# Alignment stage: following the warping path by register loads from per-row tables, with the forward wave written out row by row

**Trace summary.** How to read it: one execution, slowest core, us unless ns; L and a number is a source line. 1 busy time by engine, 2 the same in 40 slices (tenths; PEclk the granted TensorE clock), 3 DMA queues, 4 the chain that set the end, 5 groups by cost and what they waited for, 6 DMA issues and landing times. The chain is left out here.

```text
span 2929.9 us, 41463 instructions
## 1 busy us (share of the span) xinstructions
PE 1961.9 (67%) x12717; PEld 1411.5 (48%) x12717; DVE 1313.8 (45%) x4233; ACT 792.1 (27%) x2275; POOL 718.0 (25%) x1265
## 2 busy tenths in 40 slices
PE   4974999869968788886275400000369994998696
PEld 3334999734544344445165200000359994454696
DVE  2664111155655766663613566766521113365211
ACT  2521111105733466662010200000011111375132
POOL 0220222114520022220032455122012220354021
PEclk8985999968988899997588755555579997699698
DMA  4113999610002322211076200000169994000496
GB/s 137 29 29 128 364 326 325 230 46 8 14 10 70 93 44 48 43 27 54 22 270 217 39 0 0 0 10 7 58 232 337 326 324 134 2 16 20 158 347 209
DMA packets 247217, 348.38 MB, mean 119 GB/s; under 512 B 35843, under 2 KB 199076, under 8 KB 246405
## 3 DMA queue, kind: packets, MB, share of 16 engines
q1 hardware_dynamic: 227973, 309.11, 32.5%
q0 software_dynamic: 18784, 36.08, 3.6%
q10 hardware_dynamic: 320, 1.44, 0.3%
HBM read 289.32 MB, written 46.53 MB: 115 GB/s over the span
## 5 line engine op out<-in xcount | busy, mean ns | idle before, releaser
L1065 PEld LDWEIGHTS banks<-e_xt,w 128*128 128x128 f32 x3488 | 415.7, 195 | 7.5 <-issue 1.7
L1065 PE MATMUL banks<-e_xt,w 128*128 128x128 f32 x3488 | 416.3, 278 | 1.4 <-DMA w<-in_L_ffn_w_dram 1.4
L1078 PE MATMUL banks<-w,XN 128*128 128x256 f32 x1744 | 398.6, 381 | 0.0
L1078 PEld LDWEIGHTS banks<-w,XN 128*128 128x128 f32 x1744 | 324.2, 191 | 39.8
L2270 PE MATMUL banks<-t_CRP,XT 128*128 128x256 bf16 x48 | 8.7, 308 | 418.0 <-DMA XT<-dtw_path 418.0
L1117 ACT ACTIVATE XN<-banks 128x512 f32<-128x512 f32 x180 | 107.6, 598 | 659.1 <-PE banks L1065 659.1
L1038 POOL DMA_INDIRECT expert_results<-XN,dest x121 | 119.1, 984 | 592.5 <-DVE XN L1156 485.6
L1898 DVE TENSOR_REDUCE s_part_max<-banks 128x1 f32<-128x512 f32 (+1 forms) x320 | 190.8, 634 | 103.3 <-PE banks L1834 58.0
L1034 POOL DMA_INDIRECT XN<-expert_rows,source x121 | 117.6, 972 | 391.3 <-POOLq L761 221.8
L2270 PEld LDWEIGHTS banks<-t_CRP,XT 128*128 128x128 bf16 x48 | 5.2, 110 | 420.1 <-DMA XT<-dtw_path 418.9
L1939 ACT ACTIVATE s_PT<-banks 128x512 f32<-128x512 f32 (+3 forms) x384 | 174.0, 491 | 122.5 <-PE banks L1857 103.7
(11 more groups left out here) (420 smaller groups left out, 3754.9 us busy)
## 6 DMA issues: line engine op xcount, KB each, us to landing
w<-in_L_ffn_w_dram SPq DMA_DIRECT2D x156, 1024.0 KB, 7.4
w<-in_L_ffn_W_dram SPq DMA_DIRECT2D x38, 1024.0 KB, 7.9
w<-in_L_ffn_w_dram SPq DMA_DIRECT2D x48, 512.0 KB, 4.3
expert_rows<-XN SPq DMA_DIRECT2D x5, 2048.0 KB, 8.2
XN<-expert_results SPq DMA_DIRECT2D x16, 512.0 KB, 6.5
XT<-expert_results SPq DMA_DIRECT2D x12, 512.0 KB, 8.1
s_QS<-q_parts SPq DMA_DIRECT2D x96, 64.0 KB, 3.0
s_KS<-k_parts SPq DMA_DIRECT2D x96, 64.0 KB, 3.1
```

The costliest lines, as they stand in the source:

```text
L1065: ins = nc.tensor.matmul(ps[:, H_OUT + par * 2 + f // 4, f % 4 * P:(f % 4 + 1) * P], w1[:, u, k, f * P:(f + 1) * P], xt[:, par, k, :], sta ...
L1078: ins = nc.tensor.matmul(ps[:, Y_OUT[par], 0:D], hT[:, par, f, :], w2[:, u, f, :], start=(f == 0), stop=(f == fc - 1))
```

**Starting point.**

| | us |
|---|---|
| median of three runs | 2925.76 |
| profiled execution, its own time | 2931.68 |
| its span in the profile | 2929.9 |
| PE busy | 1961.9 (67%) |
| DVE busy | 1313.8 (45%) |
| ACT busy | 792.1 (27%) |
| POOL busy | 718.0 (25%) |
| PE idle ahead of its product with the path (L2270) | 418.0 |
| POOL's clear of CD ahead of the waves (L2370) | 9.5 |

**Computes.**

```python
def _dtw_cost(D):                       # D: 154 x 1024 euclidean distances
    row0 = jnp.cumsum(D[0])
    def row_step(prev_row, d_row):
        first = d_row[0] + prev_row[0]
        def col_step(left, inp):
            d_ij, up, diag = inp
            r = d_ij + jnp.minimum(jnp.minimum(up, left), diag)
            return (r, r)
        ...

def _backtrack(R, T1, T2):              # from the last cell to the first
    def step(carry, _):
        i, j, done = carry
        cd = jnp.where((i > 0) & (j > 0), R[jnp.maximum(i - 1, 0), jnp.maximum(j - 1, 0)], BIG)
        cu = jnp.where(i > 0, R[jnp.maximum(i - 1, 0), j], BIG)
        cl = jnp.where(j > 0, R[i, jnp.maximum(j - 1, 0)], BIG)
        choice = jnp.argmin(jnp.stack([cd, cu, cl]))
        ni = jnp.where(choice <= 1, i - 1, i)
        nj = jnp.where((choice == 0) | (choice == 2), j - 1, j)
        ...

def _align_one(small, large):
    R = _dtw_cost(_pairwise_euclidean(small, large))
    i_idx, j_idx, valid = _backtrack(R, T_small, T_large)
    contrib = small[i_idx] * valid[:, None].astype(small.dtype)
    return jnp.zeros((T_large, d), dtype=small.dtype).at[j_idx].add(contrib)
```

**Patch.**

- The two forward-wave loops become straight code with constant addresses. There are 169 steps instead of 176.
- GpSimd's differences go to a ring of 32 steps, two halves beside each other. ScalarE takes their signs, eight steps at a time, as bf16. The signs, not the membership, go through memory and come back by row, in six groups, while the wave goes on.
- The backward wave, the three full passes of VectorE ahead of it and GpSimd's 169 copies go. In their place VectorE makes from the signs of each row a table of 1025 entries, in three blocks: entered at column j, the row hands over the column at which the row above is entered. Then ScalarE, for the first batch entry, and GpSimd, for the second, walk the 154 rows from the last to the first: a copy of one column into `HC` records the entry column, and a register load from the row's table gives the next.
- From the entry columns VectorE makes the membership of each row by a comparison and one reversed scan over 1024 columns.
- GpSimd's clear of CD is cut in five and waits until VectorE has scaled the context (`cst`).

```diff
+                def chase(eng, copy, b):
+                    eng.wait_ge(table_made, at(table_made, 1))
+                    copy(HC[:, b, L - 1:L], column[:, S:S + 1])
+                    e = eng.value_load(to_column[2][32 * b + TAIL - 1:32 * b + TAIL, S:S + 1])
+                    for l in reversed(range(L - 1)):
+                        ins = copy(HC[:, b, l:l + 1], column[:, bass.ds(e, 1)])
+                        if l == P:
+                            ins.then_inc(tail_chased, 1)
+                        if l == P - 1:
+                            eng.wait_ge(table_made, at(table_made, 2 + b))
+                        if l >= P:
+                            e = eng.value_load(to_column[2][32 * b + l - P:32 * b + l - P + 1, bass.ds(e, 1)])
+                        elif l:
+                            e = eng.value_load(to_column[b][l:l + 1, bass.ds(e, 1)])
+                    ins.then_inc(chased, 1)
...
-                        for g, (s0, s1) in enumerate(steps_of):
-                            dve.wait_ge(skewed[g], at(skewed[g], 32))
-                            with dve.Fori(0, (s1 - s0) // 8) as t:
...
+                        def row(s, q, prev):
+                            dve.wait_ge(row_free, at(row_free, s + 1))
+                            nc.vector.tensor_tensor(M[:, q, :], R[:, prev, 0:W], R[:, prev, 1:W + 1], ALU.min)
+                            nc.vector.stream_shuffle(R[:, q, 0:1], R[:, prev, W:W + 1], down).then_inc(dve_step, 1)
+                            dve.wait_ge(dve_step, at(dve_step, step.next()))
+                            nc.vector.tensor_tensor_scan(R[:, q, 1:W + 1], M[:, q, :],
+                                                         CD[:, s, :],
+                                                         R[:, q, 0:1], ALU.min, ALU.add).then_inc(row_made, 1)
+                            dve.wait_ge(row_made, at(row_made, s + 1))
...
+                            nc.vector.tensor_scalar(left[i][:, 0:S].rearrange("p (k w) -> p k w", w=W), signs[i][:, :, 0, :], 0.0, None, ALU.is_lt)
+                            nc.vector.scalar_tensor_tensor(by_chunk, signs[i][:, :, 1, :], 0.0, column[0:rows, 0:S].rearrange("p (k w) -> p k w", w=W),
+                                                           ALU.is_gt, ALU.add).then_inc(dve_step, 1)
+                            dve.wait_ge(dve_step, at(dve_step, step.next()))
+                            nc.vector.scalar_tensor_tensor(by_chunk, signs[i][:, :, 0, :], 0.0, by_chunk, ALU.is_ge, ALU.mult).then_inc(dve_step, 1)
+                            dve.wait_ge(dve_step, at(dve_step, step.next()))
+                            nc.vector.tensor_tensor_scan(to_column[i][:, 1:S + 1], left[i][:, 0:S], V[0:rows, :], 0.0, ALU.mult, ALU.add).then_inc(table_made, 1)
...
+                        def members(i, rows, entries, to, done):
+                            lo, hi = rows
+                            nc.vector.tensor_tensor(own_row[lo:hi, 0:hi - lo], entries, ident[lo:hi, lo:hi], ALU.mult).then_inc(dve_step, 1)
...
+                            nc.vector.reduce_sum(ec[lo:hi, 0:1], own_row[lo:hi, 0:hi - lo], axis=AX_X).then_inc(dve_step, 1)
...
+                            nc.vector.tensor_scalar(V[lo:hi, :], column[lo:hi, 1:S + 1], ec[lo:hi, 0:1], None, ALU.is_equal).then_inc(dve_step, 1)
...
+                            ins = nc.vector.tensor_tensor_scan(to[:, ::-1], left[i][lo:hi, 1:S + 1][:, ::-1], V[lo:hi, :][:, ::-1], 0.0, ALU.mult, ALU.max)
...
-                        nc.gpsimd.memset(CD[:, :, :], 0.0).then_inc(cleared, 1)
-                        pool.wait_ge(cleared, at(cleared, 1))
+                        pool.wait_ge(cst, at(cst, 1))
+                        for s0, s1 in steps_of:
+                            nc.gpsimd.memset(CD[:, s0:s1, :], 0.0).then_inc(cleared, 1)
+                        pool.wait_ge(cleared, at(cleared, 5))
```

More of the change, by code:

```diff
@@ L108, in shape_constants @@
     out["dtw_start"] = start.reshape(B * 32, -1)
-    end = np.zeros((B, 32, S // 16), f)
-    end[:, 16, -1] = 1
-    out["dtw_end"] = end.reshape(B * 32, -1)[:, ::-1]
+    out["dtw_column"] = np.broadcast_to(np.arange(S + 1, dtype=f), (P, S + 1)).copy()
     def rope(freq, pos):
@@ L170, in build @@
     norms = semaphore("norms")
-    path_stored = [semaphore(f"path_stored{i}") for i in range(5)]
+    signs_stored = [semaphore(f"signs_stored{i}") for i in range(6)]
+    signs_by_row = [semaphore(f"signs_by_row{i}") for i in range(2)]
+    sign_made = semaphore("sign_made")
+    table_made = semaphore("table_made")
+    tail_chased = semaphore("tail_chased")
+    chased = semaphore("chased")
+    member_made = semaphore("member_made")
+    column_in = semaphore("column_in")
+    tail_cleared = semaphore("tail_cleared")
     pe_out = semaphore("pe_out")
@@ L2186, in alignment @@
             down = [max(l - 1, 0) for l in range(32)]
-            up = [min(l + 1, 31) for l in range(32)]
             rows_of = [(0, 32), (32, 64), (64, 96), (96, P), (P, L)]
@@ L2219, in alignment @@
                 path, path_tail = halves[:, 0:T], halves[0:3 * TAIL, T:2 * T]
-                tiles = [(b, r, n) for r in range(2) for b in range(B) for n in range(2)]
+                column = XT[:, :, :].rearrange("p k t -> p (k t)")[:, T + B * D // 2:T + B * D // 2 + S + 1]
+                by_row = XN[:, :, :].rearrange("p c d -> p (c d)").bitcast(BF16)
+                signs = [by_row[0:rows, i * 2 * S:(i + 1) * 2 * S].rearrange("p (k i w) -> p k i w", k=NC, i=2) for i, rows in ((0, P), (1, P), (2, 32 + TAIL))]
+                left = [flat_cost[0:rows, i * (S + 1):(i + 1) * (S + 1)] for i, rows in ((0, P), (1, P), (2, 32 + TAIL))]
+                to_column = [flat_cost[0:rows, i * (S + 1):(i + 1) * (S + 1)].bitcast(I32) for i, rows in ((3, P), (4, P), (5, 32 + TAIL))]
+                V = flat_cost[:, 6 * (S + 1):6 * (S + 1) + S]
+                HC = flat_cost[:, 7200:7200 + B * L].rearrange("p (b l) -> p b l", b=B)
+                own_row = flat_cost[:, 7600:7600 + P]
+                ec = flat_cost[:, 7800:7804]
+                tail_members = flat_cost[0:32 + TAIL, 8000:8000 + S // 2].bitcast(BF16)
+                tiles = [(b, r, n) for r in range(2) for b in range(B) for n in range(2)]
+                def chase(eng, copy, b):
[13 more added lines that the diff above has]
+                    ins.then_inc(chased, 1)
                 with nc.Block() as block:
@@ L2250, in _ @@
                             fetch(g)
+                        nc.scalar.copy(by_row[0:32, 4 * S:6 * S].rearrange("p (i n) -> p i n", n=512),
+                                       ones[0:32, :].unsqueeze(1).broadcast_to([32, 4, 512])).then_inc(tail_cleared, 1)
+                        for s0, s1 in sections:
+                            for l in range(s0, s1, 8):
+                                act.wait_ge(row_free, at(row_free, 3 + l + 8))
+                                nc.scalar.activation(SG[:, l:l + 8, :, :].rearrange("p s i w -> p (s i w)"),
+                                                     ND[:, l % 32:l % 32 + 8, :, :].rearrange("p s i w -> p (s i w)"),
+                                                     ACT.Sign).then_inc(sign_made, 1)
+                        act.wait_ge(row_free, at(row_free, 3 + NSTEP))
+                        nc.scalar.activation(SG[:, NSTEP - 1, :, :].rearrange("p i w -> p (i w)"),
+                                             ND[:, 8, :, :].rearrange("p i w -> p (i w)"), ACT.Sign).then_inc(sign_made, 1)
+                        chase(act, nc.scalar.copy, 0)
                     @block.tensor
@@ L2262, in _ @@
                             ins.then_inc(pe_out, 1)
[L2264 removed]
+                        pe.wait_ge(path_in, at(path_in, 16 * (3 + 6)))
                         for c in range(NT):
                             b = c // TPB
+                            if c % TPB == 0:
+                                pe.wait_ge(member_made, at(member_made, 2 + b))
                             if c >= 8:
@@ L2287, in _ @@
                             sp.dma_start(CTP[i * TAIL:(i + 1) * TAIL, :, :], tails[:, i, :, :]).then_inc(path_in, 16)
[L2288 to L2291, removed]
+                        sp.wait_ge(pe_out, at(pe_out, 8))
+                        sp.dma_start(column, a["dtw_column"]).then_inc(column_in, 16)
+                        sp.wait_ge(tail_cleared, at(tail_cleared, 1))
+                        for g, ((s0, s1), (lo, hi)) in enumerate(zip(sign_steps, sign_rows)):
+                            sp.wait_ge(sign_made, at(sign_made, -(-s1 // 8)))
                             for b in range(B):
-                                sp.dma_start(path_by_step[b, :, s0:s1, :], member_of[32 * b + 1:32 * b + 1 + NC, s0:s1, :]).then_inc(path_stored[g], 16)
-                            sp.wait_ge(path_stored[g], at(path_stored[g], 32))
```

(104 more changed lines are left out.)

54 lines of the change are left out of this document (11 added, 43 removed).

**Estimate beforehand.** It took a chain of small VectorE steps, with TensorE idle, as the bound. Removing 267 us and adding 121.5 us nets 145 us off, giving 2780 us, 8 times in 10 between 2735 and 2840 us.

**After the run.** The edit saved 5.3% of the run time.

The changed kernel takes 2773.2 us, median of four runs (2768.5 to 2774.2), beside 2927.46 us for the kernel before, now the median of four: a ratio of 0.947, with a 95% interval of 0.945 to 0.949. That is 154.3 us less. The profiled executions have spans of 2929.9 and 2766.7 us, 163.2 us apart.

The account below looks back on a forecast made before the run.

Parts of the forecast that it names:

- nearly every microsecond of this chain: Where the change acts: small VectorE steps bound the kernel while TensorE idles 418 us, so chain savings shorten the whole time.
- The forward wave: Forward wave, 169 us for 176 steps: seven steps fewer save 7 us, loop turns and computed addresses 4 us.
- the walk: After the forward wave: 153 dependent steps of load, address arithmetic and copy, 0.72 us each, adding 110 us.
- what the loop turns and computed addresses cost I put at 4 us: Forward wave: dropping loop turns and computed addresses was claimed to save 4 us.
- Its feared way to the other side: Walk: load waits for preceding copy or is far slower on GpSimd; step 1.8 us, time about 2945 us; slower 0.04.
- The start: Before the forward wave: context scaling falls from 9.8 to about 1 us once GpSimd's clear waits; about 6 us off.
- The way of the last signs to rows: After the forward wave: last differences and signs add 1.5 us; the way through memory stays as long, 5.1 us.
- the first table: Before the walks can start: three passes of 1024 columns and a scan, adding 6 us.
- the membership: After the walk: one membership, adding 4 us.
- The other two tables: During the walk: both remaining tables hide under its first 26 steps, adding nothing.
- an allowance for TensorE's clock in the stage after: Stage after: TensorE's clock may differ a little after shorter idle time; counted in the range only, no size given.

**Why the prediction came out right.**

- **Main cause.** Between the forward wave and TensorE's product the path took 256.1 us (three passes, a backward wave of 169 steps of 1.33 us, memory) and takes 141.4 us after (memory, one table, 153 steps of a walk, one membership). These 114.7 us are three quarters of the stage's 153.3 us. Of them 61.7 us come with straight code alone (256.1 less 194.4 us, with both waves written out and no walk), and 53.0 us are what tables, walk and membership save beyond that. The prediction said that nearly every microsecond of this chain is one of the whole time; TensorE's idle time ahead of its product fell from 418.0 to 270.2 us, and the time by 154.3 us. It forecast 145 us less.
- **Two errors in the sum cancelled, and that is luck.** The prediction was not right in every step. The forward wave was put at 11 us less and came out 32.8 us less; the walk was put at 110 us and took 126.0 us. The sum of 145.5 us is 8 us off the stage's 153.3; with the first error alone it would have been 24 us off, with the second alone 14 us.
- **The step that failed on the forward wave** was the term "what the loop turns and computed addresses cost I put at 4 us". With only the forward wave written out, all 176 steps kept, the kernel took 2898.91 us and the kernel before beside it 2924.87 us: 26 us, at 0.81 us a step instead of 0.96. In the loop's step the address of the scan costs 0.11 us of gap (0.15 us with it, 0.04 us without), the gap behind the scan is 0.09 us longer, and one step in eight, at the loop's turn, takes 1.2 to 1.3 us instead of 0.91. The scan, about 0.10 us longer in straight code (447 ns in the mean instead of 346), takes back part of this.
- **The step that failed on the walk** was its size, 0.72 us a step. Steady steps are 0.76 us on ScalarE and 0.80 us on GpSimd, 0.82 us in GpSimd's mean. The prediction added the load (280 ns), the arithmetic and the issue; it left out two bound checks of 18 ns and the gap behind each of the six sequencer instructions of a step, which together are busy for some 0.58 us of GpSimd's 0.80. A few steps, about one in fifteen, are 0.3 us longer on both engines (in the trace a gap of 0.91 us instead of 0.62), which makes the mean 0.82 us; their cause was not looked into. With the copy reading a constant column, so that the entry columns are not recorded, the step fell to 0.67 us and the kernel to 2748.94 us: the copy's arithmetic is in the chain.
- **Its feared way to the other side did not come.** That was a step of 1.8 us, and 2945 us in all, if a load had to wait for the copy ahead of it to retire or were far slower on GpSimd. A load does not wait for the copy ahead of it to retire. GpSimd's copies are held up to 2.09 us while VectorE makes tables, and come out in bunches (four in 2.92 us), yet GpSimd's 25 loads from the first table run from 1799.8 to 1819.4 us, 0.82 us each, no slower than the rest:

```profile
1802.00 2.29 DVE L2388 TENSOR_TENSOR_SCAN t_CD<-t_CD 128x1024 int32<-128x1024 f32 x1
1802.18 2.92 POOL L2240 COPY t_CD<-XT 128x1 f32 x4 [0.17 <-issue]
...
L2246 POOLq TENSOR_LOAD <-t_CD x25: 283/292/320, 1799.8 to 1819.4; - x25
```

  A register load on GpSimd takes 0.29 us, on ScalarE 0.28 us. The Trainium skill, "DMA: Bandwidth & Descriptors", section "Latency and other measured facts", gives a tensor_load a floor of about 600 ns; the trace does not agree: the load's own record is 0.28 to 0.30 us, and a whole step with all its arithmetic 0.76 to 0.82 us.
- **The other terms held.** The start came 6.5 us sooner (said: 6). The way of the last signs to rows took 6.1 us (said: 6.6), the first table 5.4 us (said: 6), the membership 3.9 us (said: 4). The other two tables were done at 1809.8 us, while the first 26 rows of the walk went on until 1819 us, so they hid as was said.
- **How much is the walk, how much straight code.** With both waves written out and no walk the kernel took 2837.76 us, 87 us less than the kernel before. The changed kernel is 64.6 us below that, of which 53.0 us lie between the forward wave and the product (194.4 us there, 141.4 us here). Counted in this order the greater part of the gain needed no new method, only straight code. The walk beats a straight backward wave not by the step (0.82 us against 0.97 us, 153 against 169) alone, which is 37 us; 26 us of passes fall away as well, while tables, memory and membership add 15.4 us where 4.9 us stood.
- **Open.** Of the loop's cost, the computed wait values were not tried alone: that the gap behind the scan comes from the 40 ns of arithmetic in it is read from the trace. The range had an allowance for TensorE's clock in the stage after; no run here separates such an effect from the few us by which that stage differs between executions.

**What to carry to other kernels.**

In a chain of instructions of 0.1 to 0.4 us each, count the gaps before the instructions. In the forward loop a computed address and a computed wait value cost about 0.1 us each where their arithmetic followed a wait, a little less than the smallest instruction (0.14 us), and nothing where it ran while the engine was still busy. So try straight code, or move that arithmetic ahead of the wait (which was not tried here), before a new method. A walk by register loads, each of which needs the value of the one before, costs about 0.8 us a step here and is priced by summing everything that the sequencer does in a step, bound checks and gaps too. It leaves VectorE free, but it gains only where the wave it replaces has longer steps or needs passes of its own.

**What the runs showed of the hardware.**

- **The scan and GpSimd.** A scan of 64 columns on 64 partitions takes 342 ns alone and up to 465 ns beside GpSimd's second subtraction of as many; with that subtraction left out it took 342 to 345 ns in all 169 steps. In the kernel before the two overlap too, but GpSimd starts some 0.07 to 0.1 us ahead of the scan, and the scan keeps its 346 ns. One such subtraction, whose scan starts at 1702.44 us and takes 0.34 us:

```profile
1702.34 0.28 POOL L2392 TENSOR_TENSOR t_CC<-t_R 64x64 f32 x1
```

  In the timeline of the changed kernel, two neighbouring steps show what a few hundredths of a us change:

```profile
1741.96 0.44 DVE L2364 TENSOR_TENSOR_SCAN t_R<-t_M,t_R,t_CD 64x64 f32<-64x64 f32 x1
1741.97 0.28 POOL L2444 TENSOR_TENSOR t_ND<-t_R 64x64 f32<-64x64 f32 x1
...
1742.76 0.34 DVE L2364 TENSOR_TENSOR_SCAN t_R<-t_M,t_R,t_CD 64x64 f32<-64x64 f32 x1
1742.82 0.37 POOL L2444 TENSOR_TENSOR t_ND<-t_R 64x64 f32<-64x64 f32 x1
```

  When GpSimd starts 0.01 us behind the scan, the scan is lengthened; when it starts 0.06 us behind, GpSimd is (0.37 us instead of 0.28). When GpSimd leads by 0.1 us, as in the kernel before, neither is. The Trainium skill, "SBUF — State Buffer", section "Who interferes with whom", says that these two engines share a pair of ports under an exclusive lock, and that the order of issue decides who waits. The trace agrees in that each can hold up the other. By the recorded starts the order alone does not decide: the scan is first in both steps above, and once it pays, once GpSimd does. One engine standing still for nearly the whole of the other's instruction is seen on GpSimd's copies, 0.18 us alone and up to 2.09 us beside VectorE's 2.29 us scans of 1024 columns. It is not seen on the short pair, where the one that pays takes 0.1 us longer beside an instruction of 0.28 us or more.

- **A clear beside a scaling.** VectorE's scaling of 616 columns took 9.8 us beside GpSimd's clear of 9.5 us, and 0.48 us when the clear waited for it.

- **The price of a loop.** That straight code is cheaper than a loop of eight steps a turn by 0.15 us a forward step and 0.36 us a backward step was more than the 4 us in all that the prediction had for it in the forward wave. The Trainium skill, "Runtime: NRT & Kernel Launch", section "Instruction fetch mechanics", says that a taken branch can stall the fetch of instructions when its target is not in the two pages held, and that kernels therefore prefer unrolling. Whether such a stall is part of a turn here no run shows: the turn makes one step in eight 0.3 to 0.4 us longer, and that is 0.04 to 0.05 us a step. Most of the difference lies in the gaps of the other steps, where the trace has register arithmetic: 0.11 us ahead of the scan and 0.09 us behind it in the forward wave.
